# Rough scores over 25 tiles of 128 queries in place of 28 of 112, and queries projected in half-precision parts

## What was changed

Rough scores. A tile now has TT = 128 queries, the same tiles as the 25 tiles of keys, and tiles cross the chunk borders: a step with even q handles four tiles (512 queries), one with odd q three (384 queries, starting 64 behind the chunk's start); the last tile of an image has 64. An image has 25 x 7 = 175 products (MAXIMA) instead of 196. `slot_of` places them: with four tiles three in a slot up to slot 8 and one in slot 9, with three tiles two in each of slots 0 to 8 and three in slot 9. `block_out` stands at e = 6 or e = 4, `invert` (and `second_half`) at e = 14 or e = 10. The row of maxima goes out in pieces of 128 queries; the last chunk of an image has a second, small DMA for the tile of 64.

Projection. Image 0 is projected as before. Images 1 to 3 are projected from `xs` with `proj16`, the projection's weights as a half-precision high part and a half-precision low part, two half-precision products of 448 columns that add up in one bank. `proj16` is made once in the prologue: PE folds `proj` in group 2, DVE splits it in group 3 (`split_projection`: copy, subtract, memset, each waiting for the one before). Slot 11 of the first step waits for it (`proj_split`), and slot 11 of each image's first chunk for the next image's `xs` (`spread`). The transposition takes 128 partitions in place of 112, and `proj` holds one image's weights instead of two.

```diff
-        QT = CH // NORM
-        RO = QT * NCH
-        PER_SLOT = 3
+        QT = 4
+        MAXIMA = NT * NCH
+        LAST_ROUGH = 9
+        BLOCK_AT, INVERT_AT = 2, 4
         RB, TURN_BANK, PROJECT_BANK = 3, 1, 2
         BACK_AFTER = 3
         TURN_AT, PROJECT_AT = 10, 11
@@ -676,10 +676,11 @@
         NP = 3
         prob = sb("at_prob", [128, NP, 2, CH])
         prob_last = sb("at_prob_last", [128, CH])
-        mpart = sb("at_mpart", [NORM, QT, NCH])
-        mtop = sb("at_mtop", [NORM, QT])
-        mrow = sb("at_mrow", [QT, NORM], F16)
-        proj = sb("at_proj", [128, 2, 128])
+        mpart = sb("at_mpart", [TT, QT, NCH])
+        mtop = sb("at_mtop", [TT, QT])
+        mrow = sb("at_mrow", [QT, TT], F16)
+        proj = sb("at_proj", [128, 128])
+        proj16 = sb("at_proj16", [128, 2, 2, C], F16)
...
             for b in range(B):
-                body(b, 0, b * NCH, b % 2)
-                body(b, 1, b * NCH + 1, (b + 1) % 2)
+                first = b * MAXIMA
+                two = (QT + QT - 1) * NCH
+                body(b, 0, b * NCH, b % 2, first)
+                body(b, 1, b * NCH + 1, (b + 1) % 2, first + QT * NCH)
                 with eng.Fori(0, (NCH - 3) // 2) as pair:
-                    body(b, pair * 2 + 2, pair * 2 + 2 + b * NCH, b % 2)
-                    body(b, pair * 2 + 3, pair * 2 + 3 + b * NCH, (b + 1) % 2)
-                body(b, NCH - 1, (b + 1) * NCH - 1, b % 2)
-            body(B, 0, B * NCH, B % 2)
+                    body(b, pair * 2 + 2, pair * 2 + 2 + b * NCH, b % 2, pair * two + (first + two))
+                    body(b, pair * 2 + 3, pair * 2 + 3 + b * NCH, (b + 1) % 2, pair * two + (first + two + QT * NCH))
+                body(b, NCH - 1, (b + 1) * NCH - 1, b % 2, first + MAXIMA - QT * NCH)
+            body(B, 0, B * NCH, B % 2, None)
+        def query_tiles(b, par):
+            return QT if (b + par) % 2 == 0 else QT - 1
+        def query_rows(q, a):
+            return LAST if isinstance(q, int) and q == NCH - 1 and a == QT - 1 else TT
+        def slot_of(e, b, par):
+            return min(LAST_ROUGH, e // (query_tiles(b, par) - 1))
...
                     sp.wait_ge(top_half, q + (b * NCH + 1))
-                    sp.dma_start(vh[127:128, b, columns_of(q)].rearrange("p (a t) -> p a t", t=NORM),
-                                 mrow[:, :]).then_inc(top_in, 16)
+                    at = q * CH + C * (q % 2)
+                    whole = QT - 1 if q % 2 or q == NCH - 1 else QT
+                    sp.dma_start(vh[127:128, b, at:at + whole * TT].rearrange("p (a t) -> p a t", t=TT),
+                                 mrow[0:whole, :]).then_inc(top_in, 16)
+                    if q == NCH - 1:
+                        sp.dma_start(vh[127:128, b, PIX - LAST:PIX], mrow[whole:QT, 0:LAST]).then_inc(top_in, 16)
...
                 def project(b, k, bank):
-                    pe.matmul(bank, proj[:, b % 2, :], xhat[:, b // 2, columns_of(k)],
-                              start=True, stop=True).then_inc(v_done, 1)
-                def rough_scores(b, q, i, par, e):
+                    if b == 0:
+                        pe.matmul(bank, proj[:, :], xhat[:, 0, columns_of(k)],
+                                  start=True, stop=True).then_inc(v_done, 1)
+                        return
+                    for h in range(2):
+                        ins = pe.matmul(bank, proj16[:, h, :, :].rearrange("p d c -> p (d c)"), xs[:, b, columns_of(k)],
+                                        start=(h == 0), stop=(h == 1))
+                    ins.then_inc(v_done, 1)
+                def rough_scores(b, q, i, par, base, e):
                     a, kb = divmod(e, NCH)
                     begin = b == 0 and isinstance(q, int) and q == 0
                     if e >= RB:
-                        pe.wait_ge(rough_max, i * RO + e - RB + 1)
+                        pe.wait_ge(rough_max, base + (e - RB + 1))
                     elif e == TURN_BANK and not begin:
                         pe.wait_ge(top_half, i)
                     elif e == PROJECT_BANK and not begin and before(b, q, 1)[0] in range(B - 1):
                         pe.wait_ge(vl_done, i + NCH)
-                    start = q * CH + a * NORM
-                    queries = slice(start, start + NORM) if isinstance(q, int) else bass.ds(start, NORM)
-                    pe.matmul(ps_m[0:NORM, e % RB, 0:CH], vh[:, b, queries], xs[:, b, kb * CH:(kb + 1) * CH],
+                    start = q * CH + (a * TT + (0 if query_tiles(b, par) == QT else C))
+                    w = query_rows(q, a)
+                    queries = slice(start, start + w) if isinstance(q, int) else bass.ds(start, w)
+                    pe.matmul(ps_m[0:w, e % RB, 0:CH], vh[:, b, queries], xs[:, b, kb * CH:(kb + 1) * CH],
                               start=True, stop=True).then_inc(rough_done, 1)
...
+                    if g == 2:
+                        pe.wait_ge(proj_set, 1)
+                        pe.matmul(ps_s[:, 1, 0, 0:C], mat("drop"), proj[:, 0:C], start=True,
+                                  stop=True).then_inc(proj_folded, 1)
...
                     for s in range(SL):
-                        rough = [e for e in range(PER_SLOT * s, PER_SLOT * (s + 1)) if e < RO and b < B]
...
+                        rough = [e for e in range(ro) if slot_of(e, b, par) == s]
...
                         if s == TURN_AT and b < B:
                             pe.wait_ge(top_done, i + 1)
-                            pe.transpose(ps_m[0:QT, TURN_BANK, 0:NORM], mtop[:, :],
-                                         mat("ident")[0:NORM, 0:NORM]).then_inc(top_turned, 1)
+                            pe.transpose(ps_m[0:ro // NCH, TURN_BANK, 0:TT], mtop[:, 0:ro // NCH],
+                                         mat("ident")).then_inc(top_turned, 1)
                         if s == PROJECT_AT and b < B - 1:
-                            pe.wait_ge(rough_max, i * RO + RO - 1)
+                            pe.wait_ge(rough_max, base + ro)
+                            if step == (0, 0):
+                                pe.wait_ge(proj_split, 1)
+                            if isinstance(q, int) and q == 0:
+                                pe.wait_ge(spread[b + 1], 32)
                             project(b + 1, q, ps_m[:, PROJECT_BANK, 0:CH])
...
+                def split_projection():
+                    v.wait_ge(proj_folded, 1)
+                    both = ps_s[:, 1, 0, 0:C].unsqueeze(1).broadcast_to([128, 2, C])
+                    link(v.tensor_copy(proj16[:, 0, :, :], both))
+                    link(v.tensor_tensor(proj16[:, 1, :, :], both, proj16[:, 0, :, :], ALU.subtract))
+                    v.memset(proj16[:, :, 1, C - 1:C], 0.0).then_inc(proj_split, 1)
...
-                link(v.memset(proj[:, :, :], 0.0))
-                for i in range(2):
-                    part = slice(64 * i, 64 * i + 64)
-                    for d in range(2):
-                        ins = v.tensor_scalar(proj[part, i, 64 * d:64 * d + 64], mat("drop")[part, 0:64],
-                                              vec("wc")[part], None, ALU.mult)
+                v.memset(mpart[64:128, QT - 1, :], 0.0)
+                link(v.memset(proj[:, :], 0.0))
+                low = slice(0, 64)
+                for d in range(2):
+                    ins = v.tensor_scalar(proj[low, 64 * d:64 * d + 64], mat("drop")[low, 0:64],
+                                          vec("wc")[low], None, ALU.mult)
                 link(ins)
-                for i in range(2):
-                    part = slice(64 * i, 64 * i + 64)
-                    v.tensor_copy(proj[part, i, 63:64], vec("wa")[part])
+                v.tensor_copy(proj[low, 63:64], vec("wa")[low]).then_inc(proj_set, 1)
...
+                    if g == 3:
+                        split_projection()
...
-                    for e in range(RO):
+                    count = query_tiles(b, par) if b < B else 0
+                    per = max(1, count - 1)
+                    block_at, invert_at = per * BLOCK_AT, per * INVERT_AT + 2
+                    for e in range(count * NCH if b < B else QT * NCH):
+                        a, kb = divmod(e, NCH)
                         if b < B:
-                            v.wait_ge(rough_done, i * RO + e + 1)
-                            v.tensor_reduce(mpart[:, e // NCH, e % NCH:e % NCH + 1], ps_m[0:NORM, e % RB, 0:CH],
+                            w = query_rows(q, a)
+                            v.wait_ge(rough_done, base + (e + 1))
+                            v.tensor_reduce(mpart[0:w, a, kb:kb + 1], ps_m[0:w, e % RB, 0:CH],
                                             AX.X, ALU.max).then_inc(rough_max, 1)
...
-                        if e == PER_SLOT * LAG and step not in ((0, 0), (0, 1)):
+                        if step == (0, 0) and e % per == per - 1:
+                            if e // per < NG:
+                                variance(1, e // per)
```

(30 more changed lines are left out.)

8 lines of the change are left out of this document (1 added, 7 removed).

## The computation

```python
a = jnp.einsum('bif,f->bi', x, wa)
b = jnp.einsum('bjf,f->bj', x, wb)
c = jnp.einsum('bif,bjf->bij', x * wc, x)
scores = a[:, :, None] + b[:, None, :] + c        # 4 x 3136 x 3136
attn_weight = jax.nn.softmax(scores, axis=2)
attn = jnp.einsum('bij,bjf->bif', attn_weight, x)
```

## The kernel as it stood

| what | value |
|---|---|
| median of 3 runs | 2035.29 us (2033.53 to 2036.68) |
| the profiled execution | 2037.45 us, its span 2035.7 us |
| attention's steps | about 673 to 1470 us of the span |
| PE busy over the span | 1747.7 us (86%) |
| DVE busy | 1274.7 us (63%) |
| ACT busy | 1164.8 us (57%) |

### Its profile

How to read it: one execution, slowest core, us unless ns; L and a number is a source line. 1 busy time by engine, 2 the same in 40 slices (tenths; PEclk the granted TensorE clock), 3 DMA queues, 4 the chain that set the end, 5 groups by cost and what they waited for, 6 DMA issues and landing times. The chain is left out here.

```text
span 2035.7 us, 32383 instructions
## 1 busy us (share of the span) xinstructions
PE 1747.7 (86%) x11671; PEld 644.2 (32%) x11671; DVE 1274.7 (63%) x1819; ACT 1164.8 (57%) x1565; POOL 659.9 (32%) x378
## 2 busy tenths in 40 slices
PE   5468787877765899999999999999975979999998
PEld 1011111111102434444444444444343423333333
DVE  2249989999986866666666666666357444434343
ACT  3799989999723444444444444444444655656565
POOL 0798878888542200000000000000022312222222
PEclk9799999999977899999999999999987989999999
DMA  2220210120132110000000000100021001000000
GB/s 94 86 104 32 79 69 29 65 81 35 46 127 82 32 39 14 14 15 10 14 12 15 15 14 10 46 12 14 17 79 32 1 1 46 10 7 10 7 10 9
DMA packets 25066, 72.90 MB, mean 36 GB/s; under 512 B 5360, under 2 KB 14576, under 8 KB 23536
## 3 DMA queue, kind: packets, MB, share of 16 engines
q1 hardware_dynamic: 24800, 70.28, 10.9%
q10 hardware_dynamic: 144, 0.96, 0.1%
HBM read 47.84 MB, written 13.62 MB: 30 GB/s over the span
## 5 line engine op out<-in xcount | busy, mean ns | idle before, releaser
L1206 DVE TENSOR_REDUCE at_mpart<-at_ps_m 112x1 f32<-112x448 f32 x784 | 444.4, 621 | 164.2 <-PE at_ps_m L930 164.0
L1050 ACT ACTIVATE at_prob<-at_ps_s 128x896 f32<-128x896 f32 x336 | 304.5, 917 | 422.2 <-PE at_ps_s L941 422.1
L424 DVE TENSOR_TENSOR cm_prod<-cm_ps_ev,win 128x1792 f32<-128x1792 f32 x196 | 388.6, 2018 | 16.7 <-ACT cm_ps_ev L475 9.5
L368 POOL TENSOR_TENSOR cm_diff<-front 128x1792 f32<-128x1792 f32 x98 | 320.6, 3275 | 71.8 <-POOLq L113 38.1
L1659 ACT ACTIVATE ge_hid<-ge_ps,ffn 128x448 f32<-128x448 f32 x448 | 249.7, 634 | 153.7 <-PE ge_ps L1532 153.1
L957 PE MATMUL at_ps_a<-at_prob,win 128*64 128x448 f32 x1344 | 295.8, 554 | 11.8 <-DVE attn L1193 11.8
L581 PE MATMUL cm_ps_acc<-cm_prod,cst 128*32 128x504 f32 x1568 | 223.3, 642 | 76.4 <-DVE cm_prod L424 46.2
L930 PE MATMUL at_ps_m<-front,vh 128*112 128x448 f16 x784 | 267.5, 364 | 7.7 <-DVE at_mpart L1206 5.1
L941 PE MATMUL at_ps_s<-vh,front 128*128 (+3 forms) x700 | 247.3, 353 | 0.6 <-ACT at_prob L1050 0.4
L941 PE MATMUL at_ps_s<-vl,front 128*128 (+3 forms) x700 | 246.9, 353 | 0.0
L873 POOL TENSOR_TENSOR attn<-attn 64x448 f32<-64x448 f32 x28 | 31.6, 1128 | 567.3 <-DMA attn<-attn 567.3
(11 more groups left out here) (199 smaller groups left out, 1790.2 us busy)
## 6 DMA issues: line engine op xcount, KB each, us to landing
win<-x_dram SPq DMA_DIRECT2D x28, 868.0 KB
at_rden<-rden_dram SPq DMA_DIRECT2D x28, 224.0 KB, 3.3
x_dram<-win SPq DMA_DIRECT2D x4, 962.0 KB
conv_out<-cm_cout SPq DMA_DIRECT2D x28, 112.0 KB, 3.5
win<-x SPq DMA_DIRECT2D x2, 1568.0 KB, 13.1
t_dram<-front SPq DMA_DIRECT2D x2, 1568.0 KB, 6.8
front<-attn SPq DMA_DIRECT2D x8, 392.0 KB, 6.2
attn<-attn SPq DMA_DIRECT2D x28, 112.0 KB, 2.2
```

The costliest lines, as they stand in the source:

```text
L368: pool.tensor_tensor(diff[:, s % ND, 0:n, :].rearrange("p n (r c) -> p n r c", c=W), a.rearrange("p n (r c) -> p n r c", c=W), b, ALU.subt ...
L424: v.tensor_tensor(prod[:, hs, :, 0:CH].rearrange("p s (r c) -> p s r c", c=W), ev.rearrange("p s (r c) -> p s r c", c=W), wv, ALU.mult).th ...
L1050: act.activation(prob_of(s)[0:w, 0:a, :], ps_s[0:w, (s + 1 - par) % 2, 0:a, 0:CH], ACT.Exp).then_inc(exp_done, 1)
L1206: v.tensor_reduce(mpart[:, e // NCH, e % NCH:e % NCH + 1], ps_m[0:NORM, e % RB, 0:CH], AX.X, ALU.max).then_inc(rough_max, 1)
```

## Expected

PE was taken to set attention's pace, other engines following. Terms 15.9 + 7.4 + 5.7 + 2.0 + 1.2 - 4.6 - 0.4 = 27.2 us took the median 2035.29 to 2008.1 us, range 2003 to 2017.5.

## On the chip

New time over old: 0.989, so faster.

The changed kernel takes 2011.56 us (median of 4 runs, 2009.22 to 2013.85) where the kernel before takes 2034.57 (4 runs); the ratio is 0.989, with an interval from 0.9877 to 0.9902. That is 22.4 us faster by the ratio, between 19.9 and 25.0. Forecast were 27.2 us, a time of 2008.2 in a range from 2003 to 2017.5. (The prediction's opening sentence names for PE's busy tenths; that group holds the granted clock, and how full attention is stands in the earlier trace rows.)

A forecast was written before the change was run, and what follows sets the result against it.

The forecast's parts named there:

- Fewer rough products: Three-tile steps of attention: 84 fewer products on PE at 0.189 us each, 15.9 us gained.
- The projection: Steps that project: two half-precision products cost 0.38 us instead of 0.76; 7.4 us gained over 20 steps.
- Rival C: Slot 11: projecting from `xs` saves nothing because ACT's exponential holds the slot; 2015.5 us, chance 0.06.
- Weight loads: Rough products behind single-precision sums: 128-column loads show 0.035 us less, six times in 27 steps; 5.7 us gained.
- Rival A: Rough products' weight loads give nothing (2013.8 us) or grow with their columns (2016.7 us); chance 0.17.
- `block_out`: Copy out of the sums' bank: PE's wait before slot 3 shrinks 0.18 us in eleven three-tile steps; 2.0 us gained.
- The transposition: Slot 10 of three-tile steps: PE newly waits 0.39 us for DVE's maxima in twelve steps; 4.6 us lost.
- The first steps: Step (0, 1) and first projection: wait behind the long DVE instruction 1.0 instead of about 2; together 1.2 us gained.
- The first projection's part: First projection, ahead of the wait for the top row's DMA: a gain of at most 0.7 us.
- Rival D: Slot 10's new wait drops PE's clock to 1.2 GHz, making the kernel slower than before; chance 0.02.
- The prologue: Splitting the projection weights adds 0.65 us to DVE's chain in group 3, partly absorbed; net 0.4 us lost.

The follow-up runs named there:

- everything together: Changed kernel with full last tile, eight idle products before the top row's DMA wait, earlier sums' copy, no rough products in three-tile steps' slot 9: 1989.11 us, ratio 0.9774.
- wide weights: Kernel before, with rough products loading 128 columns of weights instead of 112, except those of an image's last tile: 2029.51 us, ratio 0.9976.
- the projection alone: Kernel before with only the new projection of images 1 to 3 from `xs` in two half-precision products: 2029.84 us, ratio 0.9979.

## Review

### Why the prediction was right, and where it was short

By its own terms, in its order:

- **Fewer rough products**, 15.9 us: held. The 77 in the 26 steps are 14.55 us by the forecast's price. With the terms below as measured the steps add up: 14.55 + 7.50 + 4.58 + 1.8 - 3.6 - 2.5 = 22.3, where the casts have 22.15. In the kernel with everything together, where PE has none of these waits, four-tile and three-tile steps differ by 26.81 - 25.47 = 1.34 us, and seven products of 0.189 are 1.32.
- **The projection**, 7.4: held, 7.50 in 26 steps, those that project going from 27.87 to 27.50. Rival C is out.
- **Weight loads**, 5.7 in 27 steps: right in mechanism, 4.6 in 26 of them (wide weights), 0.18 to 0.19 in most against 0.21. Behind the sums a rough product with 128 columns has 0.20 us to the next start, as forecast, but starts 2 to 3 ns later itself. Rival A is out. Of the two rules of the Trainium skill (TensorE: Matmul & The Clock Gate), the one in the section on weight-path modes agrees with the trace, 98 ns for 128 columns against 129 for 112; the one in the section LDWEIGHTS, by which 128 columns would take longer than 112, doesn't.
- **`block_out`**, 2.0: PE's wait by the starts is 0.37 us in three-tile steps and 0.53 in four-tile ones, 0.16 x 11 = 1.8.
- **The transposition**, -4.6: the wait is there, 0.33 us instead of 0.39, 3.6 in eleven steps and 4.0 in all. PE after, slots 9 and 10 of a three-tile step; without a wait the start at 829.84 would be followed by one at 830.03:

```profile
829.08 0.35 PE L959 MATMUL at_ps_m<-front,vh 128*128 128x448 f16 x1
...
829.84 0.35 PE L970 MATMUL at_ps_s<-vl,front 128*128 x1
830.36 0.27 PE L1048 MATMUL at_ps_m<-tok,at_mtop 128*3 128x128 f32 x1 [0.17 <-DVE at_mtop L1274]
```

- **Missing altogether: the tile of 64.** The step that failed is the sentence "That a product now has 128 columns of weights doesn't lengthen its stream". It was checked for 128 columns against the scores, and the seven products with 64 in each image were priced like the others. They cost 2.5 us, and no rival and no end of the range stood for them. The row that would have told was there in the trace of before (PE at the end of slot 12 and the start of slot 0): the scores' own last tile has 64 columns in both products; from the first to the second it is 0.19 us, and from the second to the next product, with 112 columns, 0.28. It is the change of width that costs.

```profile
1421.51 0.35 PE L941 MATMUL at_ps_s<-vh,front 128*64 x1
1421.70 0.35 PE L941 MATMUL at_ps_s<-vl,front 128*64 x1
1421.98 0.40 PE L930 MATMUL at_ps_m<-front,vh 128*112 128x448 f16 x1
```

- **The first steps**, 1.2: one half held. The wait behind the long DVE instruction, 1.80 us before, is 0.91 after, where 1.0 was forecast:

```profile
716.90 0.36 PE L959 MATMUL at_ps_m<-front,vh 128*128 128x448 f16 x1 [0.91 <-DVE at_mpart L1257]
```

  The first projection's part, at most 0.7, was wrong, with its sign. The shorter projection emptied PE ahead of a DMA that takes 1.8 us, and the clock went down, 5.6 us at half speed. It took back what the other terms gained in this step: 25.7 us against 25.4 or 26.2 before, where the terms added up would have given 23.8. The 25.4 is the execution whose first step ended at the upper level, as the changed kernel's did; against it the step is 0.3 us longer. Rival D named this mechanism and looked for it in the wrong place, at the 0.33 us waits of slot 10, which leave the clock at 1.00 as the steady steps show.
- **The prologue**, -0.4: not there, to 0.04 us.

In sum: in the 26 steps 2.5 for the tile of 64, 0.9 for the load, 0.2 for the copy, less 0.7 for the wait in slot 10, is 2.9 us; step (0, 1), forecast 2.3 us shorter and measured 0.5 against the first trace of before, is 1.9. With both, 27.2 becomes 22.4. That this is the measured 22.4 to the tenth is luck: the measured interval is 5 us wide, and with the second trace of before, 25.4, it would be 21.7. The forecast is right by its mechanisms in the 26 steps, and 3 us too high there; that the three errors of size nearly cancel (0.9 + 0.2 - 0.7) is luck too.

### What to carry to other kernels

Where one engine is full, count its starts: an instruction's price is the distance to the next start. Five such terms, each from a row, gave 25.1 us for the 26 steps where 22.15 were measured, and the sixth, left out, was 2.5 of the difference. Look for the waits of that engine that are short but stand in every step: the 0.53 and 0.37 us behind one badly placed copy were worth half of this whole change, and cost two numbers to remove. And a piece of work made shorter in front of a fixed wait may be worth less than nothing, as with the projection alone in step (0, 1): ask what the engine does in the time that it leaves. Last, compare a stretch that begins behind another stage only between executions that began it at the same granted clock: the prologue's 1.3 us went with that, and not with the code.

### What the runs showed of the hardware

- A half-precision weight load of 128 columns takes 98 ns, of 112 columns 129, of 96 columns 122, of 64 columns 108 to 110. The wide one shows less where the load can't be hidden, behind single-precision products: 0.20 us to the next start instead of 0.23 or 0.24.
- Between a product with 64 columns of weights and one with 128 the load isn't taken ahead: 0.1 us on either side. With 96 or 112 columns it is, and between two products of 64 the starts are 0.19 us apart as elsewhere. Where between 64 and 96 this changes was not tried.
- Between two stretches of work, the first at the upper level, PE came back at the lower one after 1.6 us without work, for 5.6 us in six executions and 2.9 in a seventh; in the one trace with 1.17 us without work, and in the one with the gap filled, it stayed at the upper one.
